# Causal attention and routed experts: score products on 128 rows against zero-padded keys, the mask as products of an identity, maxima by one store and one load, experts' loop written out

**Trace summary.** The page is one execution under the profiler, slowest core; times in us unless marked ns, Lnnn a source line. Parts: engine busy times, 40 slices in busy tenths (PEclk is TensorE's granted clock), DMA queues, the critical chain, the costliest instruction groups (busy, mean ns, idle before and its releaser), DMA issues. The chain is left out here.

```text
span 1595.9 us, 31672 instructions
## 1 busy us (share of the span) xinstructions
PE 1310.7 (82%) x10100; PEld 899.6 (56%) x10102; DVE 985.6 (62%) x2706; ACT 790.2 (50%) x1788; POOL 832.7 (52%) x1508
## 2 busy tenths in 40 slices
PE   2899998898899989889899991379888888889850
PEld 1555455545454545545555540369878777778750
DVE  3665555555655655555565525877777666677658
ACT  0354444444454444444444452378666666667630
POOL 2244345434444434434543445516888888888860
PEclk9976657766776675775776665599999999999985
DMA  4223332322332332333233212301111111111119
GB/s 125 70 76 92 85 100 74 104 82 75 104 106 59 107 93 89 84 89 96 74 107 96 57 27 92 83 5 38 43 40 39 39 39 39 39 40 42 40 39 310
DMA packets 150238, 121.34 MB, mean 76 GB/s; under 512 B 81512, under 2 KB 110448, under 8 KB 150128
## 3 DMA queue, kind: packets, MB, share of 16 engines
q1 hardware_dynamic: 138608, 96.84, 21.0%
q0 software_dynamic: 9216, 18.89, 4.2%
q10 hardware_dynamic: 2304, 4.20, 0.7%
HBM read 71.12 MB, written 48.76 MB: 75 GB/s over the span
## 5 line engine op out<-in xcount | busy, mean ns | idle before, releaser
L534 DVE TENSOR_REDUCE neg_max<-sa 128x2 fp32r<-128x1024 f32 (+3 forms) x512 | 405.0, 810 | 226.6 <-PE sa L379 226.6
L476 ACT ACTIVATE probs<-st 128x384 f32<-128x384 f32 (+1 forms) x768 | 376.4, 524 | 274.1 <-PE st L392 263.9
L317 POOL TENSOR_SCALAR_AFFINE_SELECT probs<-probs 128x128 f32<-128x128 f32 (+1 forms) x768 | 246.5, 330 | 447.2 <-ACT probs L476 441.3
L392 PE MATMUL st<-q_stack,k_stack 32*128 32x256 f32 (+2 forms) x1024 | 360.5, 509 | 45.3 <-ACT probs L476 42.1
L372 PE MATMUL sa<-k_stack,q_stack 32*128 32x256 f32 (+2 forms) x1024 | 271.8, 499 | 37.7 <-DVE neg_max L534 30.9
L392 PEld LDWEIGHTS st<-q_stack,k_stack 32*128 32x128 f32 x1024 | 192.3, 249 | 120.4 <-ACT probs L476 109.0
L405 PE MATMUL pv<-probs,v_aug 128*32 128x512 f32 (+3 forms) x2048 | 253.5, 662 | 0.0
L1002 POOL DMA_INDIRECT xg<-xn_scratch,from_row x144 | 169.2, 1175 | 93.7 <-DVE from_row L1145 50.6
L379 PE MATMUL sa<-mask 32*128 32x128 bf16 x2048 | 212.6, 275 | 0.0
L372 PEld LDWEIGHTS sa<-k_stack,q_stack 32*128 32x128 f32 x1024 | 141.3, 246 | 106.2 <-DVE neg_max L534 51.6
L1015 POOL DMA_INDIRECT y_scratch<-z,to_row x144 | 164.0, 1139 | 35.9 <-issue 35.5
(11 more groups left out here) (176 smaller groups left out, 1711.4 us busy)
## 6 DMA issues: line engine op xcount, KB each, us to landing
q_stack<-q_scratch SPq DMA_DIRECT2D x64, 256.0 KB, 2.7
k_stack<-k_scratch SPq DMA_DIRECT2D x64, 256.0 KB, 3.0
q_scratch<-q_hi SPq DMA_DIRECT2D x32, 256.0 KB, 3.0
k_scratch<-k_hi SPq DMA_DIRECT2D x32, 256.0 KB, 3.3
y<-y_scratch SPq DMA_DIRECT2D x16, 512.0 KB, 5.8
q_scratch<-q_lo SPq DMA_DIRECT2D x17, 256.0 KB, 2.8
k_scratch<-k_lo SPq DMA_DIRECT2D x17, 256.0 KB, 3.5
x_row<-L_attn_x SPq DMA_DIRECT2D x16, 256.0 KB, 2.9
```

What stands on the lines that cost most here:

```text
L317: pool.affine_select(out=blk, in_=blk, compare_op=ALU.is_ge, fill=0.0, base=0, pattern=[[0, w], [1, P]], channel_multiplier=-1).then_inc(m ...
L392: last = nc.tensor.matmul(st[:, t % 2, at:at + w], k_stack[rows, g, kk * P:(kk + 1) * P], q_stack[rows, g, S - w:S], start=True, stop=True)
L476: nc.scalar.activation(probs[:, n % 2, j, lo:lo + w], st[:, k % 2, at:at + w], ACT.Exp).then_inc(exp_done, 1)
L534: V.tensor_reduce(neg_max[:, n % 2, 0:G * NT].rearrange("p (j i) -> p j i", i=NT) [:, 2 * pair:2 * pair + 2, i], sa[:, k % 2, :, 0:(i + 1) ...
```

**Old kernel.**

| | before |
|---|---|
| median of three runs | 1593.85 us |
| profiled execution | 1597.67 us, span 1595.9 us |
| mean granted TensorE clock | 0.774 |
| TensorE busy | 1310.7 us (82%) |
| VectorE busy | 985.6 us (62%) |
| ScalarE busy | 790.2 us (50%) |
| GpSimd busy | 832.7 us (52%) |
| attention stage, by the slices of the page | up to about 940 us |
| routing | about 940 to 1060 us |
| experts | about 1060 to 1540 us |
| combination and output | the last 50 us or so |
| idle "issue" time before the scatters, L1015 | 35.5 us |

**Computes.**

```python
h = layernorm(x)
q, k, v = split(einsum('bsd,ndh->bnsh', h, W_qkv), 3)          # 16 heads, 8 wide
attn = softmax(einsum('bnqh,bnkh->bnqk', q, k) * 8**-0.5 + causal_mask)
out = einsum('bnqk,bnkh->bnqh', attn, v).reshape(B, -1, S)
x = x + einsum('bds,nhd->bsd', out, W_out)
z = layernorm(x)
probs = softmax(z @ Wr + br);  topw, topi = top_k(probs, 2);  topw /= sum(topw)
expert(e) = ln((z + (gelu(z @ Wi + bi) * sigmoid(z @ Wg + bg)) @ Wo + bo)) * gamma + beta
x = x + sum over the two chosen experts of topw * expert(z)
```

**Patch.** Keys are kept as one zeroed plane of 128 rows for each head, with the head's 32 rows filled, so every score product takes all 128 rows of the query stack; the zeros remove the other heads. The mask is one product of a bf16 identity with a bf16 triangle of -1e10, for one or two heads at once. The eight A steps become six, with four heads at once for the two narrow query tiles. The maxima are transposed by TensorE, copied out by VectorE, and stored and loaded by one transfer each instead of one and four. Keys are loaded by four transfers a group, not one. High parts are stored by one transfer to two rows. The tokens are reordered: B0 and B1 come before PV0, and PV1 to PV3 stand together near the end of a slot; some reads of other engines' results come later. The experts' loop, eight blocks a turn in registers, is written out for all 72 blocks.

```diff
-        max_d = nc.dram_tensor("max_scratch", (2, P, R), F32).ap()
+        max_d = nc.dram_tensor("max_scratch", (2, G, S), F32).ap()
...
-        mask = sb("mask", [P, 4, P], BF16)
+        identb = sb("identb", [P, P], BF16)
+        maskneg = sb("maskneg", [P, P], BF16)
...
-        k_stack = sb("k_stack", [P, NG, S], F32R)
+        k_pad = sb("k_pad", [P, NH, S], F32R)
         v_aug = sb("v_aug", [P, 2, NT, NH, R])
-        neg_max = sb("neg_max", [P, 2, R], F32R)
-        neg_maxT = sb("neg_maxT", [P, 2, R])
+        neg_max = sb("neg_max", [P, 2, G, NT], F32R)
+        neg_maxT = sb("neg_maxT", [G * NT, 2, P])
...
+        A_STEPS = ((3, (0, 1)), (3, (2, 3)), (2, (0, 1)), (2, (2, 3)), (1, (0, 1, 2, 3)), (0, (0, 1, 2, 3)))
+        NA, NB_ = len(A_STEPS), 3 * G
...
-            0: "mT SR AR XL A0 A1 PV0 PV1 PV2 PV3 A2 B0 B1 OT A3 B2 B3 RC ON A4 B4 B5 V A5 B6 B7 A6 B8 B9 A7 B10 B11 out",
-            1: "mT SR A0 A1 PV0 PV1 PV2 PV3 A2 B0 B1 OT A3 B2 B3 RC ON A4 B4 B5 zn A5 B6 B7 A6 B8 B9 A7 B10 B11",
-            2: "mT SR A0 ln A1 PV0 PV1 PV2 PV3 zT A2 B0 B1 OT A3 B2 B3 RC xn ON A4 B4 B5 LG A5 B6 B7 A6 B8 B9 xT A7 B10 B11",
-            3: "mT SR A0 A1 PV0 PV1 PV2 PV3 Q A2 B0 B1 OT A3 B2 B3 RC ON A4 B4 B5 K A5 B6 B7 A6 ST B8 B9 A7 B10 B11",
+            0: "SR A0 B0 B1 PV0 B2 A1 B3 mT mE A2 B4 mW AR XL B5 A3 B6 V B7 A4 B8 out B9 PV1 PV2 PV3 mR B10 A5 B11 OT RC ON",
+            1: "SR A0 B0 B1 PV0 B2 A1 B3 mT mE A2 B4 mW B5 A3 B6 B7 A4 ln2 B8 B9 PV1 PV2 PV3 mR rs2 B10 A5 B11 OT RC zn ON",
+            2: "SR A0 B0 B1 PV0 B2 A1 B3 mT mE A2 zT B4 mW B5 A3 ln B6 B7 A4 LG B8 B9 PV1 PV2 PV3 mR rs1 B10 A5 LGa B11 OT RC xn ON",
+            3: "SR A0 B0 B1 PV0 B2 A1 B3 mT mE A2 xT B4 mW B5 A3 Q B6 B7 A4 Ql B8 B9 PV1 PV2 PV3 K mR B10 A5 Kl ST B11 OT RC ON",
         }
-        AHEAD = {"SR": 4, "A": 3, "mT": 2, "B": 1, "PV": 0, "OT": 0, "RC": 0, "ON": 0}
-        BATCH_OF = {"ln": 2, "xn": 2, "xT": 2, "Q": 2, "K": 2, "ST": 2, "V": 1, "XL": 0,
-                    "AR": -1, "out": -1, "zn": -1, "zT": -1, "LG": -1}
-        FIRST = "ln xn xT Q K ST SR0 SR1 SR2 SR3 V"
-        LAST = "AR out zn zT LG"
+        AHEAD = {"SR": 4, "A": 3, "mT": 2, "mE": 2, "mW": 2, "mR": 2, "B": 1, "PV": 0, "OT": 0, "RC": 0, "ON": 0}
+        BATCH_OF = {"ln": 2, "rs1": 2, "xn": 2, "xT": 2, "Q": 2, "Ql": 2, "K": 2, "Kl": 2, "ST": 2, "V": 1, "XL": 0,
+                    "AR": -1, "out": -1, "ln2": -1, "rs2": -1, "zn": -1, "zT": -1, "LG": -1, "LGa": -1}
...
-                for half, (hi, lo, to, terms) in enumerate(((q_hi, q_lo, q_d, (0, 1, 0)), (k_hi, k_lo, k_d, (0, 0, 1)))):
+                        sp.wait_ge(stacked[g], 16 * (1 + G) * b)
+                for half, (hi, lo, to, hi_rows, lo_row) in enumerate(((q_hi, q_lo, q_d, slice(0, 3, 2), 1),
+                                                                      (k_hi, k_lo, k_d, slice(0, 2), 2))):
                     sp.wait_ge(hi_done, 2 * b + half + 1)
                     sp.wait_ge(lo_done, 2 * b + half + 1)
-                    for c in range(TERMS):
-                        sp.dma_start(to[:, c, :], (hi, lo)[terms[c]][:, :].bitcast(F32)).then_inc(qk_stored, 16)
+                    sp.dma_start(to[:, hi_rows, :], hi[:, :].bitcast(F32).unsqueeze(1).broadcast_to([P, 2, S]))\
+                        .then_inc(qk_stored, 16)
+                    sp.dma_start(to[:, lo_row, :], lo[:, :].bitcast(F32)).then_inc(qk_stored, 16)
...
-                for stack_, of in ((q_stack, q_d), (k_stack, k_d)):
-                    sp.dma_start(stack_[:, g, :].bitcast(F32),
-                                 of.rearrange("m c s -> (m c) s")[P * g:P * g + P, :])\
+                sp.dma_start(q_stack[:, g, :].bitcast(F32), q_d.rearrange("m c s -> (m c) s")[P * g:P * g + P, :])\
+                    .then_inc(stacked[g], 16)
+                for j in range(G):
+                    sp.dma_start(k_pad[R * j:R * j + R, G * g + j, :].bitcast(F32),
+                                 k_d.rearrange("m c s -> (m c) s")[P * g + R * j:P * g + R * j + R, :])\
                         .then_inc(stacked[g], 16)
...
-                elif kind == "mT":
-                    g = n % NG
+                elif kind == "mW":
                     sp.wait_ge(maxT_done, n + 1)
                     if n >= 2:
-                        sp.wait_ge(max_landed[(n - 2) % NG], 16 * G * ((n - 2) // NG + 1))
-                    sp.dma_start(max_d[n % 2, :, :], neg_maxT[:, n % 2, :]).then_inc(max_stored, 16)
+                        sp.wait_ge(max_landed[(n - 2) % NG], 16 * ((n - 2) // NG + 1))
+                    sp.dma_start(max_d[n % 2, :, :].rearrange("j (i q) -> (j i) q", i=NT), neg_maxT[:, n % 2, :])\
+                        .then_inc(max_stored, 16)
+                elif kind == "mR":
                     sp.wait_ge(max_stored, 16 * (n + 1))
-                    by_u = max_d[n % 2, :, :].rearrange("(u m) r -> m u r", m=R)
-                    for j in range(G):
-                        sp.dma_start(q_stack[R * j + MROW:R * j + MROW + 1, g, :].bitcast(F32)
-                                     .rearrange("p (i u r) -> p i u r", i=NT, r=R),
-                                     by_u[NT * j:NT * j + NT, :, :].unsqueeze(0)).then_inc(max_landed[g], 16)
+                    sp.dma_start(q_stack[MROW::R, n % NG, :].bitcast(F32), max_d[n % 2, :, :])\
+                        .then_inc(max_landed[n % NG], 16)
...
-            for c in range(4):
-                cols = [mask[:, m, :].rearrange("p (a c) -> p a c", c=4)[:, :, c] for m in range(4)]
-                c_(pool.memset(cols[0], 2.0 ** (60 - 40 * c - 2)))
-                c_(pool.memset(cols[1], -(2.0 ** (40 * c - 60))))
-            c_(pool.memset(mask[:, 2, :], -(2.0 ** 40)))
-            c_(pool.memset(mask[:, 3, :], 1.0))
-            for j in range(G):
-                blk = mask[R * j:R * j + R, 0:3, :]
-                c_(pool.affine_select(out=blk, in_=blk, compare_op=ALU.is_ge, fill=0.0, base=0,
-                                      pattern=[[0, 3], [1, P]], channel_multiplier=-4))
-                c_(pool.affine_select(out=blk, in_=blk, compare_op=ALU.is_ge, fill=0.0, base=3,
-                                      pattern=[[0, 3], [-1, P]], channel_multiplier=4))
-                blk = mask[R * j:R * j + R, 3, :]
-                c_(pool.affine_select(out=blk, in_=blk, compare_op=ALU.is_ge, fill=0.0, base=-1,
-                                      pattern=[[-1, P]], channel_multiplier=4))
+            c_(pool.tensor_copy(identb[:, :], ident[:, :]))
+            c_(pool.memset(maskneg[:, :], 0.0))
+            c_(pool.affine_select(out=maskneg[:, :], in_=maskneg[:, :], compare_op=ALU.is_ge, fill=MASK, base=0,
+                                  pattern=[[-1, P]], channel_multiplier=1))
...
-                i, pair, g = NT - 1 - s // 2, s % 2, n % NG
+                (i, heads), g = A_STEPS[s], n % NG
...
-                for h in range(2):
-                    j = 2 * pair + h
-                    rows = slice(R * j, R * j + R)
-                    nc.tensor.matmul(sa[:, s % 2, h, 0:width], q_stack[rows, g, i * P:(i + 1) * P],
-                                     k_stack[rows, g, 0:width], start=True, stop=True)
-                for m in range(2):
-                    for h in range(2):
-                        j = 2 * pair + h
-                        rows = slice(R * j, R * j + R)
-                        left, right = ((3, 2), (0, 1))[m]
-                        last = nc.tensor.matmul(sa[:, s % 2, h, i * P:(i + 1) * P], mask[rows, left, :],
-                                                mask[rows, right, :], start=False, stop=True, skip_group_check=True)
+                each = len(heads) // 2
+                for h, j in enumerate(heads):
+                    at = (h % each) * 2 * P
+                    nc.tensor.matmul(sa[:, s % 2, h // each, at:at + width], q_stack[:, g, i * P:(i + 1) * P],
+                                     k_pad[:, G * g + j, 0:width], start=True, stop=True)
+                for bank in range(2):
+                    diagonal = sa[:, s % 2, bank, :].rearrange("p (e k) -> p e k", e=each)[:, :, i * P:(i + 1) * P]
+                    last = nc.tensor.matmul(diagonal, identb[:, :],
+                                            maskneg[:, :].unsqueeze(1).broadcast_to([P, each, P]),
+                                            start=False, stop=True, skip_group_check=True)
                 last.then_inc(sa_written, 1)
...
-                rows = slice(R * j, R * j + R)
                 for kk, at, w in ([(0, 0, 512)], [(1, 0, 384)], [(3, 0, 256), (2, 256, 256)])[third]:
-                    last = nc.tensor.matmul(st[:, t % 2, at:at + w], k_stack[rows, g, kk * P:(kk + 1) * P],
-                                            q_stack[rows, g, S - w:S], start=True, stop=True)
+                    last = nc.tensor.matmul(st[:, t % 2, at:at + w], k_pad[:, G * g + j, kk * P:(kk + 1) * P],
```

(98 more changed lines are left out.)

**Estimate beforehand.** TensorE was taken to bound the attention stage, slowed by its granted clock. From 1594 us, 195 us for attention and 30 us for the written-out loop were subtracted, near 1370; the prediction was 1375 us, between 1305 and 1450.

**After the run.** The kernel now needs 10.0% less time.

The kernel takes 1437.51 us (median of four runs, 1433.05 to 1439.74) against 1596.64 us before: ratio 0.8996, 95% interval 0.8953 to 0.9038. One execution of one kernel further on was 1.8% above the fastest of its four, at a lower clock, and is left out of that kernel's time as a slow one. The profiled execution of after has a span of 1431.3 us, 164.6 us less than before.

What follows compares the result with a forecast made beforehand.

Steps and rivals of the forecast that it cites:

- What bounds the stage: Attention stage: TensorE sets the pace, busy 403.71 of 440 us; VectorE, about 8.1 us a group, stays below.
- the reading of the clock: Attention stage: 32-row work does not hold TensorE's high clock (0.67 against 0.98 in the experts' stage); 128 rows would.
- The forecast's way to the slower side: Attention stage: clock stays low despite 128-row score products, about 17 us a group, kernel about 1730 us; chance of slower 0.06.
- The price: Attention stage: heads on different row quarters no longer overlap, so a group needs 9.8 us of TensorE, about 11.3 with stalls.
- the score products: Attention group: 11,264 score columns, 44 products of 256 columns at 0.12 us each, 5.3 us.
- masks: Attention group: mask products of 2,048 columns, about 0.9 us.
- value products: Attention group: 4.50 us at the low clock level, about 2.3 us at the high one.
- projections and transposes: Attention group: remaining TensorE work, about 1.3 us.
- The allowance for stalls: Attention group: stalls raise the 9.8 us of TensorE work to about 11.3 us.
- The saving: Attention stage: 64 groups go from 14.4 us each to about 11.3, saving about 195 us.
- One wait: Attention stage: joined maxima transfers and the new transpose run two groups ahead, off the path, so no cost was counted.
- The loop: Experts' stage: writing out 72 blocks removes about half of GpSimd's idle issue time before gathers and scatters, some 30 us.

**Why the prediction was right, and where it was wrong.**

The main cause of the gain is the granted clock of TensorE, which the score products hold up when they use 128 rows and not 32. In the attention stage it was 0.67 before and is 1.00 after, and the stage, measured between the first and the last value products, went from 892.6 to 726.5 us, which is the whole gain. With the score products put back on 32 rows, and the identity mask, the order, the joined transfers and the written-out loop left in place, the kernel took 1647.4 us at a clock of 0.73 in that stage, against 1446.8 us at 0.99 for its partner with 128 rows (both with eight score steps a group and not six): 201 us for this one edit. The other way round, 128 rows alone on the old kernel lifted the clock to 0.97, but took it only from 1597.5 to 1542.8 us, 55 of the 160 us. The clock is needed for the gain and does not make it alone: most of what it gave was first spent on more work of TensorE, part of which the other edits took back.

**What bounds the stage, and the reading of the clock, were right.** The forecast took TensorE as the pace setter, saw a clock of 0.67 beside 0.98 in the experts' stage, and put it down to the 32-row products. The Trainium skill's page "TensorE: Matmul & The Clock Gate", section "What's actually happening", says that the clock is throttled by default and activity releases it. Busy time in the profile did not decide the clock here: 489.92 of 500 us busy on 32 rows went with 0.73. What in the 32-row form lets the clock fall, the rows in use or the overlap of heads, no run separates. The forecast's way to the slower side, 128 rows staying at the low level and about 1730 us, did not come about.

**The price was right in kind and too small in size.** TensorE's busy time of a group, as if it all ran at the high level (busy share times clock times the time of a group), was 0.916 x 0.67 x 14.17 = 8.7 us before and is 0.948 x 1.00 x 11.53 = 10.9 us after. The forecast had 9.8. The term that was mis-sized is the score products: 44 times 0.12 us, 5.3 us, after the spacing of the experts' products, which stand in long rows of one kind. In TensorE's timeline of after (start, duration, instructions) they stand in twos and fours between others:

```profile
503.74 0.73 PE L382 MATMUL st<-q_stack,k_pad 128*128 128x384 f32 x2
504.38 0.62 PE L365 MATMUL sa<-k_pad,q_stack 128*128 128x384 f32 x2
504.84 0.28 PE L369 MATMUL sa<-maskneg,identb 128*128 128x128 bf16 x2
504.94 0.64 PE L382 MATMUL st<-q_stack,k_pad 128*128 128x384 f32 x2
505.43 0.74 PE L365 MATMUL sa<-k_pad,q_stack 128*128 128x256 f32 x4
506.01 0.39 PE L369 MATMUL sa<-maskneg,identb 128*128 128x256 bf16 x2
506.16 0.72 PE L382 MATMUL st<-q_stack,k_pad 128*128 128x256 f32 x4
506.80 1.50 PE L395 MATMUL pv<-probs,v_aug 128*32 128x384 f32 x24
```

Four products of 256 columns take 0.58 us (505.43 to 506.01) or 0.64 us (506.16 to 506.80) to the start of the next kind, where four times 0.12 is 0.48; another four of the same slot did take 0.48. Added up from start to start over one slot (500.31 to 510.10 us), the A products (for the row maxima) took 2.9 us and the B products (the transposed scores) 3.75 us, 6.7 us together and not 5.3, on average 0.15 us for 256 columns and not 0.12. Why a product among others takes longer is not shown by a run. The other terms held: masks 0.7 us against 0.9, value products 0.99 + 1.44 = 2.4 us against 2.3, and some 1.1 us left for projections and transposes against 1.3. The allowance for stalls, 1.5 us, was too large (0.6 us measured), so the group of 11.3 us that was forecast came out at 11.53.

**The saving, 195 us forecast, was 166 us.** Part is that 0.2 us a group; the rest is the start: the group before was taken as 14.4 us, from a stage length read off the slices of the page, and was 14.17.

**One wait was put at nothing.** The forecast had the transfers of the maxima off TensorE's path, as they run two groups ahead. In after they are its longest wait in the attention stage, 11.5 of 500 us in 13 places, about 0.3 us of the 0.6 us of stalls a group. It comes with the new token order: with eight score steps in the old order TensorE never waited for them, and the kernel took 1437.5 us against 1446.8 with the new.

**The loop was wrong.** The idle "issue" time of GpSimd before its indirect transfers was taken for register and loop work, half of which would go, 30 us. It is the same with the loop and without, 0.30 us before three of a block's four transfers; the experts' stage lasted 475.6 us in both traces, and the old kernel with only the loop written out took 1602.95 us against 1599.76. This term and the 29 us too much in the attention stage make up 59 of the 62.5 us from 1375 to 1437.5; both erred to the same side.

**What the forecast did not see: the step from 128 rows alone to the whole gain, 105 of 160 us.** The old kernel with 128 rows alone took 1542.8 us. With the identity mask in place of the 32-row mask products it took 1492.9, 50 us less, and with the statistics of the new rows read a little later 1447.1, another 46 us less. These two edits are three fifths of the gain, yet only on top of the clock. The forecast priced the mask in its new form alone; what the old one costs between 128-row products it did not say. TensorE's work of a group at full rate was 12.3 us with the 128 rows and the 32-row mask, and 11.1 us with the identity mask. From the mask's start to the next score product went 0.22 us, and then 0.09. A change between 32 and 128 rows makes such a gap by itself: with the same two identity products in both kernels, score products on 128 rows followed after 0.10 us and score products on 32 rows after 0.22 us. The later read had no term in the forecast: it takes away a stall of VectorE on GpSimd, 4.2 us a batch, that left TensorE idle for 2.9 us and was followed by a stretch at clock 0.50. The last 10 us, from 1447.1 to 1437.5, are not told apart by a run: the joined steps bring about 9 us, the new token order costs about 9, and the rest lies with the other late reads and the joined transfers of maxima and high parts, which were not tried alone. All these edits together on 32 rows made the kernel 50 us slower than before, not faster; which of them costs there was not tried.

**What to carry to other kernels.**

Look at the granted clock of the stage before counting columns: products packed on 32 rows did less work per group at full rate (8.7 us against 10.9) and still lost, as they ran at 0.67. Do not mix the two forms: small 32-row products between 128-row ones took back most of what the clock gave (1542.8 us for the old kernel with both, 1492.9 with the mask on 128 rows too). When TensorE is made the pace setter at the high level, look next for the waits that come once a batch, since one here cost its idle time and a stretch at the low level behind it. And before paying for a loop to be written out, see whether the gap that is blamed on the loop is also there between two instructions of one iteration.

**What the runs showed of the hardware that was not expected.**

- Rows that hold only zeros did not keep the clock down: three quarters of each key plane are zeros, and the clock stood at 1.00 for the window of 500 us.
- On 32 rows the clock fell from 1.00 to 0.50 while TensorE was busy for 1.87 and 2.00 of 2 us (512 to 516 us of the kernel with the score products put back on 32 rows), so here it fell without a stretch of idle time; in the old kernel with planes and identity mask it fell to 0.50 after 2.88 us idle.
- GpSimd stands idle for 0.30 us before an indirect transfer (0.19 to 0.20 before the one after its small power operation), whether the code is a loop or a straight line.
- Score products start 0.10 us after two small 128-row products when they are on 128 rows too, and 0.22 us after them when they are on 32 rows (both at clock 1.00).
